# Norms applied by channel, rows of 1/std by TensorE and through DRAM, output by channel: an image-patch block on one NeuronCore

## The chip, the cores and the metric

One NeuronCore of a Trainium2 chip runs the whole program. The metric is the time of one execution on the device in microseconds (us); a lower one is better.

## The reference

64 images of 3 x 224 x 224 are cut into 14 x 14 patches of 16 x 16 x 3 pixels: 196 tokens each, 768 values a token. Everything is fp32. Cut to what matters (`ln` is the norm without learned factors, `(x - mean) / sqrt(var + 1e-5)`):

```python
h = patches @ W.T + b + pos                       # 196 tokens x 256 channels an image
n = ln(h)                                         # the first norm
s = causal((n @ qk) @ n.T / 16)
h = h + softmax(s) @ (n @ ov)
n = ln(h)                                         # the second norm
p = shift_by_one_token(n)                         # a zero token in front
r = sigmoid((mu_r * n + (1 - mu_r) * p) @ W_r)
k = (mu_k * n + (1 - mu_k) * p) @ W_k
out = h + r * (relu(k) ** 2 @ W_v)
```

## The kernel before, in words

**Tiles.** The images go in 32 pairs. A pair has 392 tokens, held in one of two layouts. In the channel layout a tile is [128, 2, 392]: channels in the partitions, in two halves of 128, and tokens in the free dimension. In the token layout it is [98, 4, 256]: 98 tokens in the partitions, four blocks (two of each image), channels in the free dimension. Each fp32 operand of a matmul is split in a high part (a copy to the fp32r type) and a low part (the rest), and each product is three matmuls, high x high, high x low and low x high (`three_pass`, lines 643 to 647). So behind each tile come a copy on ScalarE (L311) and a subtraction on VectorE (L452) or GpSimd (L269, L281).

**Stages of a pair**, over four steps of the program:
1. Embedding (`embed`, psZ), 36 matmuls of 392 columns; ScalarE adds the bias and writes hT by channel (L322).
2. hT is transposed by TensorE into the token layout, h (`turned_back`, L686, eight transposes). VectorE takes the statistics of h per token (L464 to L480), GpSimd raises the variance to the power -1/2 and forms the shift (L275, L278), and ScalarE and VectorE normalise two blocks each, since mean and 1/std are columns in this layout (L328, L487). `turned` (L678) brings the result xn back by channel, eight transposes more, into psX.
3. q by channel, values by token, scores; VectorE masks the scores and takes their maxima (L624), ScalarE Exp; six transposes of the weights (L743), attention (psW), and VectorE adds it to h: h2 (L555), by token.
4. The second norm likewise, on h2: statistics, xn2, eight transposes (psY), copied into x2T with one free column ahead, so that the shift by a token is a shift by a column. VectorE forms dif (L594), xr and xk (L585). Projections with W_r (tanh in place of the sigmoid), W_k (relu on ScalarE, product on VectorE, L572) and W_v. VectorE makes gate = (tanh + 1) * product (L634) by channel.
5. gate is transposed back by token (`turned_back`, eight transposes, y5), VectorE adds half of it to h2: res (L535), which SP stores to DRAM, rows of 256 channels.

**Order.** Each engine has a fixed list of work for a step, written out by hand, and the steps overlap pairs: step s has the embedding of pair s + 1, stages 2 and 3 of pair s (Exp's transposes and attention in step s + 1), the projections of pair s - 2 and the store of pair s - 3. Two steps are a loop's body; the first five and the last ones are written out. In a step TensorE does, in this order: the transposes of P, hT and gate; attention; W_r; the first half of the embedding; W_k; the transposes of xn; a part of the embedding; q; the transposes of xn2; values; scores; the rest of the embedding; W_v. `keep_warm` adds transposes of the identity that nobody reads, 146 in all: 28 ahead of the first embedding and the rest in steps 1, 2, 32 and 33 (the table WARM). PSUM has four tensors of two banks each: psX, psW, psY, psZ. SP's queue loads the pixels and stores the result; ScalarE's queue loads the weights.

Of the kernel before, what the change touches and what calls it, by code (L numbers as in the profile page):

```python
# [6 lines left out]
F32 = mybir.dt.float32  # L27
# [7 lines left out]
T = G * G  # L35
# [10 lines left out]
UNROLL = 2  # L46
PEELED = 5
LOOPED = (STEPS - 2 - PEELED) // UNROLL * UNROLL
LAST = 3
# [3 lines left out]
WARM = {(0, "Z"): 28, (1, "X6"): 12, (2, "X6"): 16, (STEPS, "Y5"): 6, (STEPS, "X6"): 6, (STEPS, "X7"): 8,  # L53
        (STEPS, "Y2"): 30, (STEPS, "Y4"): 8, (STEPS + 1, "Y5"): 22, (STEPS + 1, "Y3"): 10}


Z_PLAN = {"X1": [], "Y3r": [(0, range(PC))], "X2": [(1, range(3))], "X4": [(1, range(3, PC))]}

Z_PLANS = {0: {"X1": [(0, range(PC)), (1, (0,))], "Y3r": [], "X2": [(1, (1, 2))], "X4": [(1, range(3, PC))]},
           1: {"X1": [(0, range(PC))], "Y3r": [(1, (0,))], "X2": [(1, (1, 2))], "X4": [(1, range(3, PC))]}}  # L60
# [14 lines left out]


def due(count):

    return not isinstance(count, int) or count > 0


def live(s):

    if s.base is not None:
        return True, True, True, True, True
    k = s.off
    return k + 1 < STEPS, k < STEPS, 1 <= k <= STEPS, 2 <= k <= STEPS + 1, 3 <= k <= STEPS + 2


def mixes(X, xr, xk):  # L90

    return (xr, xk) if X else (xk, xr)


def block_kernel(nc, x, Wp, b, qk, ov, Wr, Wk, Wv, mu_r, mu_k, pos, out):
    with ExitStack() as ctx:
# [10 lines left out]
        ident = sb("ident", [128, 128])  # L107
        mask_f = sb("mask_f", [TT, 2, TT])
# [5 lines left out]
        raw_p = sb("raw_p", [128, PC, D])  # L114
        WpH, WpL = sb("WpH", [128, PC, D], F32R), sb("WpL", [128, PC, D], F32R)
        raw = [sb(f"raw_{n}", [128, DC, D]) for n in ("qk", "ov", "Wr", "Wk", "Wv")]
# [5 lines left out]
        mix_weights = list(zip(raw, (qkH, ovH, WrH, WkH, WvH), (qkL, ovL, WrL, WkL, WvL)))  # L122


        pix = [sb(f"pix{k}", [128, PC, PAIR]) for k in range(2)]
        patH, patL = sb("patH", [128, PC, PAIR], F32R), sb("patL", [128, PC, PAIR], F32R)
        hT = sb("hT", [128, DC, PAIR])

        h = [sb(f"h{k}", [TT, 4, D]) for k in range(2)]
        xn = sb("xn", [TT, 4, D])  # L130
# [6 lines left out]

        xn2 = sb("xn2", [TT, 4, D])
        x2T = sb("x2T", [128, DC, 2, T + 1])
        dif = sb("dif", [128, DC, PAIR])  # L140
# [6 lines left out]
        res = [sb(f"res{k}", [TT, 4, D]) for k in range(2)]  # L147
# [3 lines left out]
        neg_mean2 = {v: sb(f"neg_mean2{v}", [TT, 4]) for v in "XY"}  # L151
        m2_eps = {v: sb(f"m2_eps{v}", [TT, 4]) for v in "XY"}
        var_eps = {v: sb(f"var_eps{v}", [TT, 4]) for v in "XY"}
        neg_mean = {v: sb(f"neg_mean{v}", [TT, 4]) for v in "XY"}
        rstd = {v: sb(f"rstd{v}", [TT, 4]) for v in "XY"}
        shift = {v: sb(f"shift{v}", [TT, 4]) for v in "XY"}
        neg_max = sb("neg_max", [TT, 2, 2])
        masked = sb("masked", [TT, 2, 3 * TT])
        top = sb("top", [TT, 2])
        row_sum = sb("row_sum", [TT, 2, 2])  # L160
        row_inv = sb("row_inv", [TT, 2, 2])

        psX, psW, psY, psZ = ps("psX"), ps("psW"), ps("psY"), ps("psZ")


# [6 lines left out]
        s_zero = sem("x2T_zeroed")  # L172
        s_bias = sem("bias_summed")
        s_wph, s_wpl = sem("wp_high"), sem("wp_low")
        s_wh, s_wl = sem("weights_high"), sem("weights_low")
        s_pix = [sem(f"pix_loaded{k}") for k in range(2)]
        s_zh, s_zl = sem("patches_high"), sem("patches_low")
        s_zl_pool = sem("patches_low_by_pool")
        s_zp, s_ze = sem("embed_pe"), sem("embedded")
        s_x1, s_x2, s_x3, s_x4, s_x5, s_x6, s_x7 = (sem(f"x{k}_pe") for k in range(1, 8))  # L180
        s_h = sem("h_in_token_layout")
# [4 lines left out]
        s_shift = {v: sem(f"shift_done{v}") for v in "XY"}  # L186
# [18 lines left out]
        block = ctx.enter_context(nc.Block())  # L205

        def schedule(eng, prologue, step):

            prologue()
            for s in range(PEELED):  # L210
                step(At(s), s)
# [659 lines left out]
```

## Time and profile before

| | |
|---|---|
| median of 3 runs | 877.6 us (877.58 to 877.63) |
| the profiled execution, its own time | 877.85 us |
| its span, from the first to the last instruction | 876.1 us |
| granted TensorE clock, mean | 0.997 |
| TensorE matmuls | 6162, of which 146 are warm-up transposes |
| DMA | 53.84 MB in 19643 packets |

The times are device microseconds. The profile is of one execution. PE is TensorE's matmuls, PEld its weight loads, DVE VectorE, ACT ScalarE, POOL GpSimd, SP SyncE; L12 is line 12 of the kernel. Matmuls are pipelined: one lasts about twice as long as the distance from its start to the next one's, so what a matmul costs is read from start to start.

### The profile page before, as it was taken

The page shows a single profiled execution, that of the slowest core. Times are in us where ns is not written, and L with a number is a line of the kernel's source. Part 1 is how long each engine was busy: PE and PEld are TensorE (multiplying, and loading weights), DVE is VectorE, ACT ScalarE, POOL GpSimd, SP SyncE. Part 2 cuts the span into 40 slices and gives each one's busy share as a digit, 9 for nine tenths or more (in the row PEclk, how much of TensorE's full clock was granted, in tenths as well). Part 3 has the DMA queues.
Part 4 walks back from the last instruction along what each step waited for, and adds up shares of the span by engine and source line. Part 5 has one row for each costly group of instructions (what it writes and reads, how often), then busy time and mean ns, then how long its engine had stood idle before and what let it go on. Part 6 is the DMA issues. An engine that isn't in the chain of part 4 may idle for free.

```text
span 876.1 us, 17904 instructions
## 1 busy us (share of the span) xinstructions
PE 856.1 (98%) x6162; PEld 837.7 (96%) x6162; DVE 699.1 (80%) x1968; ACT 547.6 (63%) x1257; POOL 349.3 (40%) x355
## 2 busy tenths in 40 slices
PE   7799999999999999999999999999999999999997
PEld 7789999999999999999999999999999999999897
DVE  4477788788888888888788878878888888887875
ACT  5456666765666766666676665676566676666642
POOL 2133444444344444344444344444434444534331
PEclk9999999999999999999999999999999999999999
DMA  7100222210222210122211122221022221110001
GB/s 261 56 17 41 74 74 76 74 49 26 73 73 73 73 55 23 69 73 73 73 63 36 48 73 73 73 73 55 18 73 73 73 73 55 25 68 20 19 19 38
DMA packets 19643, 53.84 MB, mean 61 GB/s; under 512 B 1696, under 2 KB 14240, under 8 KB 15648
## 3 DMA queue, kind: packets, MB, share of 16 engines
q1 hardware_dynamic: 18464, 51.39, 17.2%
q10 hardware_dynamic: 1152, 2.10, 0.7%
q8 instruction: 16, 0.26, 0.1%
q14 instruction: 11, 0.09, 0.0%
HBM read 40.64 MB, written 12.85 MB: 61 GB/s over the span
## 4 chain that ended last, share of the span: by engine, by line
PE 94%; ACT 2%; issue 1%; POOL 1%; DVE 1%; DMA 1%; DVEq 0%; ACTq 0%; POOLq 0%
PE psY L645 8%; PE psZ L645 8%; PE psY L647 8%; PE psY L646 8%; PE psZ L646 7%; PE psZ L647 7%; PE psW L645 6%; PE psW L647 6%; PE psW L646 6%; PE psX L645 5%; PE psX L646 5%; PE psX L647 5%; PE psY L686 3%; PE psX L686 3%; PE psY L678 3%; PE psX L678 2%
## 5 line engine op out<-in xcount | busy, mean ns | idle before, releaser
L645 PE MATMUL psZ<-patH,WpH 128*128 128x392 f32 x384 | 135.3, 352 | 3.2 <-DVE patL L452 2.6
L646 PE MATMUL psZ<-patL,WpH 128*128 128x392 f32 x384 | 131.4, 342 | 0.0
L647 PE MATMUL psZ<-patH,WpL 128*128 128x392 f32 x384 | 130.9, 341 | 0.0
L269 POOL TENSOR_TENSOR patL<-pix,patH 128x784 fp32r<-128x784 f32 x32 | 67.3, 2102 | 149.1 <-ACT patH L311 149.1
L281 POOL TENSOR_TENSOR xrL<-xr,xrH 128x392 fp32r<-128x392 f32 x64 | 80.1, 1272 | 98.5 <-ACT xrH L311 98.5
L452 DVE TENSOR_TENSOR patL<-pix,patH 128x784 fp32r<-128x784 f32 x64 | 101.4, 1585 | 20.4 <-ACT patH L311 20.3
L328 ACT ACTIVATE xn<-h,shiftX,rstdX 98x256 f32<-98x256 f32 x64 | 35.0, 595 | 96.0 <-POOL shiftX L278 96.0
L281 POOL TENSOR_TENSOR kkL<-kk,kkH 128x392 fp32r<-128x392 f32 x60 | 60.7, 1033 | 57.2 <-ACT kkH L311 57.2
L645 PEld LDWEIGHTS psZ<-patH,WpH 128*128 128x128 f32 x384 | 72.3, 188 | 4.8 <-issue 3.5
L311 ACT ACTIVATE patH<-pix 128x784 fp32r<-128x784 f32 x96 | 75.5, 858 | 0.0
L275 POOL TENSOR_TENSOR rstdY<-var_epsY,minus_half 98x4 f32<-98x4 f32 x32 | 32.2, 1007 | 104.4 <-DVE var_epsY L480 104.4
L645 PE MATMUL psW<-ovH,xnTH 128*98 128x256 f32 x256 | 73.7, 288 | 0.0
L646 PEld LDWEIGHTS psZ<-patL,WpH 128*128 128x128 f32 x384 | 72.5, 189 | 0.0
L647 PEld LDWEIGHTS psZ<-patH,WpL 128*128 128x128 f32 x384 | 72.4, 188 | 0.0
L647 PE MATMUL psW<-ovH,xnTL 128*98 128x256 f32 x256 | 71.8, 281 | 0.0
L646 PE MATMUL psW<-ovL,xnTH 128*98 128x256 f32 x256 | 71.8, 280 | 0.0
L452 DVE TENSOR_TENSOR qL<-psX,qH 128x392 fp32r<-128x392 f32 x64 | 33.3, 562 | 48.1 <-ACT qH L311 48.1
L634 DVE SCALAR_TENSOR_TENSOR gate<-gate,psY 128x392 f32<-128x392 f32 x64 | 35.9, 563 | 44.8 <-PE psY L647 44.8
L275 POOL TENSOR_TENSOR rstdX<-var_epsX,minus_half 98x4 f32<-98x4 f32 x32 | 33.8, 1057 | 94.8 <-DVE var_epsX L480 94.8
L322 ACT ACTIVATE hT<-psZ,bias 128x392 f32<-128x392 f32 x64 | 37.1, 580 | 52.6 <-PE psZ L647 52.6
L389 ACT ACTIVATE gate<-psY 128x392 f32<-128x392 f32 x62 | 30.9, 498 | 57.9 <-PE psY L647 57.9
L645 PE MATMUL psX<-xnTH,qH 128*98 128x98 f32 (+1 forms) x256 | 64.4, 252 | 0.0
(130 smaller groups left out, 2858.0 us busy)
## 6 DMA issues: line engine op xcount, KB each, us to landing
pix<-in_x SPq DMA_DIRECT2D x31, 1176.0 KB, 5.1
out<-res SPq DMA_DIRECT2D x32, 392.0 KB
pix<-in_x SPq DMA_DIRECT2D x3, 392.0 KB, 6.0
raw_p<-in_L_tok_W ACTq DMA_DIRECT2D x3, 256.0 KB, 5.4
raw_qk<-in_L_attn_qk ACTq DMA_DIRECT2D x1, 256.0 KB, 6.3
raw_ov<-in_L_attn_ov ACTq DMA_DIRECT2D x1, 256.0 KB, 6.4
raw_Wr<-in_L_ffn_W_r ACTq DMA_DIRECT2D x1, 256.0 KB, 6.6
raw_Wk<-in_L_ffn_W_k ACTq DMA_DIRECT2D x1, 256.0 KB, 6.8
```

The source lines that it names most:

```text
L269: pool.tensor_tensor(patL[:, 2:4, :], pix[k % 2][:, 2:4, :], patH[:, 2:4, :].bitcast(F32), ALU.subtract).then_inc(s_zl_pool, 1)
L275: pool.tensor_tensor(rstd[v][:], var_eps[v][:], minus_half[:], ALU.pow).then_inc(s_rstd[v], 1)
L281: return pool.tensor_tensor(o[:, c, :], full[:, c, :], high[:, c, :].bitcast(F32), ALU.subtract)
L311: return act.activation(o, i, ACT.Copy)
L322: act.activation(hT[:, m, :], psZ[:, m, 0:PAIR], ACT.Identity, bias=bias[:, m:m + 1]).then_inc(s_ze, 1)
L452: return dve.tensor_tensor(o, full, high.bitcast(F32), ALU.subtract)
L634: dve.scalar_tensor_tensor(gate[:, c, :], gate[:, c, :], 1.0, psY[:, c, 0:PAIR], ALU.add, ALU.mult).then_inc(s_gated, 1)
L645: pe.matmul(o, lh, rh, start=first, stop=False)
L646: pe.matmul(o, lh, rl, start=False, stop=False)
L647: return pe.matmul(o, ll, rh, start=False, stop=last)
L678: mm = pe.transpose(o[:, c, t * TT:(t + 1) * TT], src[:, t, c * 128:(c + 1) * 128], ident[0:TT, 0:TT])
L686: mm = pe.transpose(o[0:TT, t // 2, (t % 2) * D + c * 128:(t % 2) * D + (c + 1) * 128], src[:, c, t * TT:(t + 1) * TT], ident[:])
```

## The change

The matmuls of the projections, the embedding, values, scores and attention keep their shapes and numbers. What is changed:

- The first norm is applied by channel. qk and ov are centred once in the prologue, so that the mean of h needs no subtraction (the rows of both lose their column means by way of four matmuls with a tile of 1/256; qk also loses its row means and takes in the factor 1/16). What is left is the factor 1/std of each token, along the free dimension. GpSimd makes it a column of [98, 4]; `row_x` transposes each column, read with stride zero as [98, 128], with four transposes, and gets the factor in all 128 partitions, in psB. VectorE multiplies hT by it (`xn`), into psB.
- For the second norm h2 itself is transposed, into psC (the free column ahead is there now), and copied as h2T. 1/std and shift of the pair (98 x 8 floats) go to DRAM and come back into all 128 partitions (`line_y`, `row_of_y`, SP's queue). VectorE multiplies and adds, in place in psC (`x2_scaled`, `x2_shifted`); both read rowY with a step of eight floats.
- The mix is mu * x + (1 - mu) * previous: ScalarE makes the second term (`previous_r`, `previous_k`), VectorE adds the first. The square of relu(k) is ScalarE's. W_v is halved at load.
- The result is formed by channel: GpSimd adds h2T to gate (`result`), SP stores gate, and the host reorders it. The transposes of gate and res are gone.
- Pairs spread over one step more, the tiles of patches are double, the order of every engine's work is new, loads of pixels are issued by ScalarE, and of the warm-up transposes only the first 28 stay.

The diff, cut to its core:

```diff
-        psX, psW, psY, psZ = ps("psX"), ps("psW"), ps("psY"), ps("psZ")
+        rowY = [sb(f"rowY{k}", [128, 2 * PAIR]) for k in range(2)]
+        lineY = nc.dram_tensor("lineY", (2, 2 * PAIR), F32, kind="Internal").ap()
+        psA, psB, psC, psD = ps("psA"), ps("psB"), ps("psC"), ps("psD")
+        def row_y(a, j):
+            return rowY[a.side()][:].rearrange("p (n j i h) -> p j i h n", j=2, i=2, h=2)[:, j]
...
         @block.sync
+            def line_y(a):
+                    sp.wait_ge(s_shift, a.times(1, 1))
+                    sp.dma_start(lineY[k].rearrange("(n t) -> n t", n=TT), rstdY_shift[:].rearrange("p j t -> p (j t)")
+                                 ).then_inc(s_line["Y"][k], 16)
+            def row_of_y(a):
+                    sp.wait_ge(s_line["Y"][k], a.times(8, 16 - 8 * k))
+                    sp.dma_start(rowY[k][:], lineY[k].partition_broadcast(128)).then_inc(s_row["Y"][k], 16)
+            def step(s):
+                store(s + -3)
+                line_y(s)
+                row_of_y(s)
...
         @block.gpsimd
+            def result(a, c):
+                    pool.wait_ge(s_gated, a.times(DC, c + 1))
+                    pool.tensor_tensor(gate[:, c, :], gate[:, c, :], h2T[a.side()][:, c, :], ALU.add
+                                       ).then_inc(s_sum, 1)
+            def step(s):
+                kk_low(s + -4, 0); kk_low(s + -4, 1)
+                patches_low(s + 2)
+                xk_low(s + -3, 0); xk_low(s + -3, 1)
+                result(s + -4, 0); result(s + -4, 1)
+                xr_low(s + -3, 0)
+                rstd_x(s + 1)
+                rstd_y(s + -1)
+                xr_low(s + -3, 1)
...
         @block.scalar
-            def normed(v, a, src, dst):
-                act.wait_ge(s_shift[v], a.times(1, 1))
-                for t in (0, 1):
-                    act.activation(dst[:, t, :], src[:, t, :], ACT.Identity,
-                                   bias=shift[v][:, t:t + 1], scale=rstd[v][:, t:t + 1]).then_inc(s_norm[v], 1)
+            def previous(a, c, rest, o, s_mixed, s_done):
+                    act.wait_ge(s_x2b, a.times(DC, c + 1))
+                    act.activation(by_image(o[:, c, :]), shifted(c)[:, :, 0:T], ACT.Copy, scale=rest[:, c:c + 1]
+                                   ).then_inc(s_done, 1)
+            def square(a, c):
+                    act.activation(kk[:, c, :], kk[:, c, :], ACT.Square).then_inc(s_kk, 1)
...
         @block.vector
-            def normed(v, a, src, dst):
-                dve.wait_ge(s_shift[v], a.times(1, 1))
-                for t in (2, 3):
-                    dve.tensor_scalar(dst[:, t, :], src[:, t, :], rstd[v][:, t:t + 1], shift[v][:, t:t + 1],
-                                      ALU.mult, ALU.add).then_inc(s_norm_dve[v], 1)
+            def xn(a, c):
+                    dve.wait_ge(s_row["X"], a.times(1, 1))
+                    dve.tensor_tensor(normed(c), hT[k][:, c, :], normed(1), ALU.mult).then_inc(s_xn, 1)
+            def x2_scaled(a, c):
+                    dve.wait_ge(s_row["Y"][k], a.times(8, 16 - 8 * k))
+                    dve.wait_ge(s_h2T, a.times(DC, c + 1))
+                    tokens = by_image_block(shifted(c)[:, :, 1:T + 1])
+                    dve.tensor_tensor(tokens, tokens, row_y(a, 0), ALU.mult).then_inc(s_x2a, 1)
+            def x2_shifted(a, c):
+                    dve.tensor_tensor(tokens, tokens, row_y(a, 1), ALU.add).then_inc(s_x2b, 1)
+            def step(s):
+                maxima(s + -1, 0); maxima(s + -1, 1)
+                variance("X", s); variance("Y", s + -2)
+                values_low(s + -1, 0); values_low(s + -1, 1)
+                inverse(s + -1)
+                x2_shifted(s + -3, 0)
+                turned_low(s + -1, 0)
+                x2_scaled(s + -3, 1)
+                xn(s, 0)
+                x2_shifted(s + -3, 1)
+                xn(s, 1)
+                turned_low(s + -1, 1)
+                xn_low(s, 0); xn_low(s, 1)
+                patches(s + 2, 0)
+                second_h(s + -1, 0)
+                mix_k(s + -3, 0); mix_k(s + -3, 1)
+                second_h(s + -1, 1)
+                mix_r(s + -3, 0)
+                statistics_y(s + -1, 0)
+                gated(s + -4, 0)
+                q_low(s, 0)
+                gated(s + -4, 1)
+                statistics_y(s + -1, 1)
+                q_low(s, 1)
+                mix_r(s + -3, 1)
+                statistics_x(s + 1, 0); statistics_x(s + 1, 1)
+                x2_scaled(s + -2, 0)
+                patches(s + 2, 2)
...
         @block.tensor
-                    turned(psX, xn, s_x2)
...
-                    turned(psY, xn2, s_y2)
...
-                    y5()
+            def row_x(a):
+                    pe.wait_ge(s_rstd["X"], a.times(1, 1))
+                    freed(pe, (a + -1, s_vl, 2, 2), (a + -1, s_ql, DC, 2), (a + -1, s_xnl, DC, 2))
+                    for t in range(4):
+                        mm = pe.transpose(normed(1)[:, t * TT:(t + 1) * TT], rstdX[:, t:t + 1].to_broadcast([TT, 128]),
+                                          ident[0:TT, 0:TT])
+            def turn_h2(a, c):
+                    for t in range(4):
+                        mm = pe.transpose(o, h2[a.side()][:, t, c * 128:(c + 1) * 128], ident[0:TT, 0:TT])
+            def step(s):
+                turn_h2(s + -3, 1)
+                turn_exp(s + -1, 1)
+                row_x(s)
+                embeds(s + 1, 1, range(3), ()); embeds(s + 1, 1, range(3, PC), ())
+                attention(s + -1, 0)
+                project_r(s + -4, 0)
+                attention(s + -1, 1)
+                project_q(s, 0)
+                project_r(s + -4, 1)
+                project_kv(s + -4, 0); project_kv(s + -4, 1)
+                project_q(s, 1)
+                by_token(s + 1, 0)
+                turn_h2(s + -2, 0)
+                by_token(s + 1, 1)
+                project_k(s + -3, 0)
+                values(s, 0)
+                scores(s, 0); scores(s, 1)
+                values(s, 1)
+                project_k(s + -3, 1)
+                embeds(s + 2, 0, range(3), (0, 1))
+                turn_exp(s, 0)
+                embeds(s + 2, 0, range(3, PC), (2,))
```

`freed` waits until whoever used the PSUM bank last has read it. `mixed` is VectorE's `mu * x + previous`; `by_token` transposes hT.

## Rows read from the trace of the kernel before

**Rows 1.** The page, part 1: busy us (share of the span) and instructions by engine.

```profile
PE 856.1 (98%) x6162; PEld 837.7 (96%) x6162; DVE 699.1 (80%) x1968; ACT 547.6 (63%) x1257; POOL 349.3 (40%) x355
```

**Rows 2.** Busy time by stage: stretch, length, each engine's busy us (instructions), clock, DMA share, GB/s.

```profile
0.00:27.02 27.02, 18.08 (x93) 16.41 (x94) 12.85 (x24) 12.23 (x19) 7.84 (x13) 1.00 0.60 212
27.02:91.91 64.89, 61.34 (x443) 58.57 (x444) 43.97 (x132) 37.83 (x91) 19.22 (x20) 0.97 0.14 47
91.91:819.31 727.40, 727.40 (x5267) 716.02 (x5265) 604.16 (x1708) 473.62 (x1093) 309.76 (x308) 1.00 0.17 60
...
870.40:876.10 5.70, 1.08 (x8) 0.83 (x8) 1.42 (x3) 0.00 (x0) 0.00 (x0) 0.85 0.23 70
```

**Rows 3.** The chain of waits: start us, us, what; transposes of hT, steps 3 and 31.

```profile
91.91 0.87 PE psX L686 x8
...
819.31 0.88 PE psX L686 x8
```

**Rows 4.** Timeline of PE in a steady step: start us, us, engine, line, out<-in, count.

```profile
403.42 1.04 PE L686 MATMUL psX<-ident,hT 128*98 128x128 f32 x8
404.29 1.04 PE L686 MATMUL psY<-ident,gate 128*98 128x128 f32 x8
405.09 0.36 PE L645 MATMUL psW<-VH,PTH 98*98 98x256 f32 x1
...
414.62 0.34 PE L647 MATMUL psY<-xkH,WkL 128*128 128x392 f32 x1
414.81 0.84 PE L678 MATMUL psX<-ident,xn 98*128 98x98 f32 x8
415.43 0.42 PE L645 MATMUL psZ<-patH,WpH 128*128 128x392 f32 x1
```

**Rows 5.** Groups of DVE by line and shape: busy us, mean ns, idle before, releaser.

```profile
L535 DVE SCALAR_TENSOR_TENSOR res<-psY,h 98x512 f32<-98x512 f32 x64 | 41.2, 686 | 13.4 <-PE psY L686 13.4
...
L572 DVE TENSOR_TENSOR kk<-psY,kk 128x392 f32<-128x392 f32 x64 | 33.3, 559 | 2.7 <-ACT kk L401 2.7
L594 DVE TENSOR_TENSOR dif<-x2T 128x392 f32<-128x392 f32 x64 | 33.2, 561 | 1.3 <-ACT x2T L311 1.3
L452 DVE TENSOR_TENSOR xnTL<-psX,xnTH 128x392 fp32r<-128x392 f32 x64 | 33.0, 557 | 2.5 <-ACT xnTH L311 2.5
...
L487 DVE TENSOR_SCALAR xn<-h,rstdY,shiftY 98x256 f32<-98x256 f32 x64 | 23.6, 412 | 15.9 <-POOL shiftY L278 15.9
```

**Rows 6.** Timelines of DVE and POOL in one steady step: the low parts of the patches.

```profile
406.13 0.96 DVE L452 TENSOR_TENSOR patL<-pix,patH 128x784 fp32r<-128x784 f32 x1
407.41 2.25 DVE L452 TENSOR_TENSOR patL<-pix,patH 128x784 fp32r<-128x784 f32 x1 [0.31 <-ACT patH L311]
...
406.71 2.12 POOL L269 TENSOR_TENSOR patL<-pix,patH 128x784 fp32r<-128x784 f32 x1 [3.98 <-ACT patH L311]
```

**Rows 7.** Groups of ACT and POOL by line and shape.

```profile
L322 ACT ACTIVATE hT<-psZ,bias 128x392 f32<-128x392 f32 x64 | 37.1, 580 | 52.6 <-PE psZ L647 52.6
L328 ACT ACTIVATE xn<-h,shiftY,rstdY 98x256 f32<-98x256 f32 x64 | 35.0, 595 | 37.9 <-POOL shiftY L278 37.8
...
L311 ACT ACTIVATE kkH<-kk 128x392 fp32r<-128x392 f32 x64 | 32.1, 531 | 5.2 <-DVE kk L572 3.3
...
L281 POOL TENSOR_TENSOR kkL<-kk,kkH 128x392 fp32r<-128x392 f32 x60 | 60.7, 1033 | 57.2 <-ACT kkH L311 57.2
```

**Rows 8.** Timelines of the beginning and of the end.

```profile
22.95 2.61 POOL L275 TENSOR_TENSOR rstdX<-var_epsX,minus_half 98x4 f32<-98x4 f32 x1 [2.85 <-DVE var_epsX L480]
...
28.05 0.53 PE L646 MATMUL psZ<-patL,WpH 128*128 128x392 f32 x1
...
869.96 0.56 DVE L634 SCALAR_TENSOR_TENSOR gate<-gate,psY 128x392 f32<-128x392 f32 x1 [0.52 <-PE psY L647]
...
872.65 0.32 SPq L244 DMA_DIRECT2D out<-res  x1
```

**Rows 9.** The transfers: issue, KB each, median us to landing; the slowest small load.

```profile
pos_s<-in_pos SPq DMA_DIRECT2D x1, 1.0 KB, 6.1
```

More of the change, by code:

```diff
@@ L209, in schedule, with freed, pair_number @@
             prologue()
-            for s in range(PEELED):
-                step(At(s), s)
+            for s in range(FIRST, PEELED):
+                step(At(s))
             with eng.Fori(0, LOOPED, UNROLL) as base:
                 for j in range(UNROLL):
-                    step(At(PEELED + j, base), PEELED + j)
-            for s in range(PEELED + LOOPED, STEPS + LAST):
-                step(At(s), s)
+                    step(At(PEELED + j, base))
+            for s in range(PEELED + LOOPED, LAST + 1):
+                step(At(s))
+        def freed(eng, *users):
+            for a, s_read, per_pair, count in users:
+                if a.exists():
+                    eng.wait_ge(s_read, a.times(per_pair, count))
+                    return
+        def pair_number(a):
+            n = a.times(1)
+            if a.base is not None:
+                n = nc.s_assert_within(n, 0, STEPS - 1, skip_runtime_bounds_check_because=
+                                       "the loop's steps are at least 4 from either end")
+            return n
         @block.sync
@@ new lines, in low, with xr_low, xk_low, kk_low @@
+            def low(a, c, s_high, full, high, o, s_done):
+                if a.exists():
+                    pool.wait_ge(s_high, a.times(DC, c + 1))
+                    pool.tensor_tensor(o[:, c, :], full[:, c, :], high[:, c, :].bitcast(F32), ALU.subtract
+                                       ).then_inc(s_done, 1)
+            def xr_low(a, c):
+                low(a, c, s_xrh, xr, xrH, xrL, s_xrl)
+            def xk_low(a, c):
+                low(a, c, s_xkh, xk, xkH, xkL, s_xkl)
+            def kk_low(a, c):
+                low(a, c, s_kkh, kk, kkH, kkL, s_kkl)
@@ new lines, in tanh, with relu @@
+            def tanh(a, c):
+                if a.exists():
+                    if c == 0 and due(a.times(8)):
+                        k = (a.off - 1) % 2
+                        act.wait_ge(s_out[k], (a + -1).times(8, 16 - 8 * k))
+                    act.wait_ge(s_r, a.times(DC, c + 1))
+                    act.activation(gate[:, c, :], psD[:, c, 0:PAIR], ACT.Tanh, scale=0.5).then_inc(s_tanh, 1)
+            def relu(a, c):
+                if a.exists():
+                    if due(a.times(DC, c - 1)):
+                        act.wait_ge(s_kkl, a.times(DC, c - 1))
+                    act.wait_ge(s_k, a.times(DC, c + 1))
+                    act.activation(kk[:, c, :], psA[:, c, 0:PAIR], ACT.Relu).then_inc(s_relu, 1)
@@ L483, in normed @@
[L483 to L493 removed]
+                k = a.side()
@@ L707, in keep_warm @@
-            def keep_warm(k, phase):
-                bank = psW if 0 < k < STEPS else psZ
-                for _ in range(WARM.get((k, phase), 0)):
-                    pe.transpose(bank[:, 0, 0:128], ident[:], ident[:])
+                    if c // 2 in lows and (c % 2 == 0 or c == chunks[0]):
+                        pe.wait_ge(s_zl[c // 2], a.times(1, 1))
+                    mm = three_pass(psD[:, m, 0:PAIR], (WpH[:, c, e], WpL[:, c, e]),
+                                    (patH[a.side()][:, c, :], patL[a.side()][:, c, :]), c == 0, c == PC - 1)
```

1053 lines of the change are left out of this document (554 added, 499 removed).

## The prediction, made blind

> **What bounds the kernel now.** I read the page's first part, then the busy time by stage. TensorE (PE) is busy 98% of the span, VectorE (DVE) 80%, ScalarE (ACT) 63%, GpSimd (POOL) 40% [rows 1]. By stage the answer is sharper: from 91.91 to 819.31 us PE is busy 727.40 of 727.40 us at the full clock (2.4 GHz, shown as 1.00), while DVE has 604.16, ACT 473.62 and POOL 309.76 us [rows 2]. So in the steady stage every wait ends before PE needs it, and only PE's own work counts. The chain of waits shows the same instruction group, the transposes of hT, at 91.91 (step 3) and 819.31 us (step 31) [rows 3]: 28 steps, 25.98 us each. Thirty-two pairs are then 831.4 us of PE work; the other 44.7 us of the span (876.1) are fill and drain.
>
> **PE, steady step.** The eight transposes of hT take 0.87 us start to start, the eight of gate 0.80 us up to the next matmul, the eight of xn (98 columns) 0.62 us [rows 4]. The change
> - drops the transposes of gate (output leaves by channel): -0.80 us;
> - drops those of the first xn: -0.62 us;
> - transposes h2 in place of the second xn: the same shape, 0;
> - adds row_x: four transposes of a 98x1 column read with stride zero into 98x128. Nearest row: xn's, same shape, 0.62/8 = 0.08 each, 0.31 us. Upper bound hT's 0.11 each, 0.44; lower bound nothing saved further, 0.31. I take 0.31.
>
> Blocks of transposes between matmuls number three in a step before and three after, so what a change between the two kinds costs stays. Projections, values, scores, attention, embedding keep count and shape. Sum -1.11 us: 24.87 us a step, 795.8 us for 32 pairs, if PE still waits for nothing.
>
> **DVE** has 604.16/28 = 21.6 us a step [rows 2]. Gone: half of both norms (4 x 0.37 = 1.5), kk's product 1.04, res 1.29, dif 1.04, two small ones 0.16: -5.0. Added: two products xn and four x2 instructions in PSUM (scaled, shifted), each like xnTL, 33.0/64 = 0.52: +3.1 [rows 5]. Net 19.7 of 24.87 us. Two unknowns. First, patL takes 0.96 us alone and 2.25 us beside POOL's subtraction [rows 6]; POOL gets busier, so both of a step's two may meet it: +1.3. The new DVE instructions read one operand from PSUM, as xnTL does, which keeps its 0.52. Second, the row of Y is read with a step of eight elements (32 bytes), which no row shows. Bounds: nothing (0.52), or the factor of the most hindered read here, 2.25/0.96 = 2.3, so 1.2 us: +2.7 us over four. I take nothing for the sum, since 23.7 us, with both at their ends, still fits 24.87.
>
> **ACT** 16.9 us [rows 2]: norms -2.2, Square 2 x 0.50 like kkH, previous 4 x 0.58 like hT (a column operand): +3.3 [rows 7]; with the pixel load now issued here, 0.3 as SP takes for one [rows 8], it has 18.3 us. **POOL** 11.1: shiftX -0.2, result 2 x 1.03 to 1.27 like kkL: 13.2 us. Neither bounds.
>
> **Waits that replace others.** I walked one step in issue order with these durations (a matmul of 392 columns 0.18 us start to start, 414.62 to 414.81 [rows 4]; six of them, one project call, 1.07), PE's start of the step as 0. Where PE could stop: (a) turn_exp of image 0 behind scores, 4 us of PE work between, against some 2 us of maxima and Exp; (b) row_x at 0.8, with 1/std ready at about -2.3; (c) project_q at 7.6 against xnL at 4.9; (d) project_kv at 9.7 against kkL at 7.8; (e) project_k at 14.2 against xkL at 12.0; (f) scores at 16.6 against qL at 14; (g) the next embedding at 21.2, which needs maxima (about 19.7) to free psD; (h) project_r's bank at 8.6 against hT copied at 7.3. Smallest margins 1.3 to 1.5 us (g, h). SP's queue: the store of a pair stands ahead of line_y and row_of_y, but its result is ready 8 us before them; both DMAs land at worst in 6.1 us each as the smallest load does [rows 9], 12 us, where 18 us lie between shift and x2_scaled. ACT's queue: the load waits for patL of the step before, long done. POOL: rstd_y's wait for the last line holds xr_low, which PE needs some 6 us later. Cover for all this is the other stages' PE work; it is gone only in fill and drain.
>
> **Fill.** By the counts (6.4 us for the 36 embedding matmuls, steps 0 to 2 of 15, 18.6 and 25 us) PE had 65 us of work until 91.91, so 27 us were lost [rows 2]. After: 1/std of pair 0 still comes at 25.6 us, POOL's first power taking 2.61 us from 22.95 [rows 8]; the weights' centring (some 3 us of DVE) lies beside it. By then PE has done 10.5 us: 15.2 lost. Matmuls behind the wait before ran 0.53 us instead of 0.34 [rows 8], at the level of 1.2 GHz; again some 2 us lost. Later steps have more work between producer and consumer than before (waits and warm-up transposes cost 11 us before: 64.9 less 54 of work); I allow 2. Together 19.
>
> **Drain.** One step more. From the last scores on, my walk gives 31.2 us of PE work and 5.7 us idle: 1.1 before attention, then 1.6 to 2 each time project_kv follows the last project_k, whose relu, Square, copy and subtraction take 4.1 us; 6. Behind the last matmul: gate 0.56, result 1.1, store 3.45 (872.65 to the end 876.1) [rows 8]: 5.2 us, where before it was 6.2 from the last matmul (about 869.9).
>
> Sum: 795.8 + 19 + 6 + 5.2 = 826 us of span. The profiled execution took 877.85 for its span of 876.1, 1.75 us around it: 828 us. The median of the runs, 877.6, is 0.25 lower, which I leave out. Forecast 828.
>
> **Rivals.**
> A, the edges cost more: all 118 warm-up transposes behind the prologue go (146 to 28), and the drain has gaps up to 2 us. For: the clock did fall behind the 4 us gap at 22.9; the last stretch shows 0.85 [rows 2]. Against: my gaps are half as long. If a third of fill and drain work runs at 1.2 GHz, 30 us of it cost 10 more: 838 us.
>
> B, strided reads, DVE comes late: strided rows at 1.2 us and slow patL make 23.7 us, and the margins of (g) and (h) are used up, as DVE also waits for h2T and row_x each step. PE then stands 0.5 to 1 us a step: 844 to 860. Against: DVE idles 4.4 us a step now without hurting PE.
> The Trainium skill, SBUF — State Buffer, section Door 1, says SBUF is read in lines of 16 bytes and each crossing to a new line is paid for, so that fp32 with a step over four elements is slow. Every element read from rowY lies in another line; by that rule B would hold, some 850 us. No row of this trace shows it.
>
> C, slower: the four x2 instructions take far longer than any bound, and DVE becomes the bound. It decides where DVE exceeds 26.5 us, since 32 x 26.5 + 30 + 1.75 = 880: with patL at its worst (21.0 us) each of the four must take 1.9 us instead of 0.52. At 2.3 us each: DVE 28.1 a step, 932 us. For: an unmeasured access pattern. Against: nothing in the trace is slowed over 2.3 times.
>
> D, it doesn't do what it says: PE waits return the 1.11 us a step, through the many bank releases now spelled out; 876 to 879. Little speaks for it.
>
> **Chances.** Forecast (819 to 834) 0.60, A 0.14, B 0.15, C 0.07, D 0.02, under 819 0.02. A measurement of this kernel tells some 0.2% (1.8 us) from no change. Range: it takes in A and nearly all of B, 819 to 856. Low end: row_x at 0.31, fill and drain 8 us better than walked. Faster 0.91, same 0.02, slower 0.07.
>
> **What would show it.** PE busy without gap over the steady stage, 24.9 us from one step's hT transposes to the next; 26 transposes a step, row_x's at 0.08 us; x2_scaled at 0.56 us in the rows by form (1.2 is B, above 1.9 C); waits of PE under 0.3 us a step; 1.2 GHz only around 26 us. Wrong: a PE wait on DVE or ACT that recurs in every step, or a granted clock under 0.97 for the whole.

## The result and the profile after

The changed kernel takes 819.4 us (median of 4 runs, 818.8 to 822.6) against 877.6 us (4 runs, 877.6 to 879.1): a ratio of 0.934, 95% interval 0.931 to 0.937. Forecast were 828 us, with a range of 819 to 856. The profiled execution took 818.8 us, of which 817.0 are its span.

The page of the changed kernel, part 1, to be read against [rows 1]:

```profile
PE 797.4 (98%) x5668; PEld 786.0 (96%) x5668; DVE 651.6 (80%) x1781; ACT 572.1 (70%) x1321; POOL 393.4 (48%) x394
```

Its busy time by stage, columns as in [rows 2]. The first two stretches are those of before; from 97.58 us step 4 runs, at 773.41 the last scores end.

```profile
0.00:27.02 27.02, 22.63 (x120) 20.61 (x120) 14.14 (x32) 12.65 (x19) 6.10 (x13) 1.00 0.75 257
27.02:91.91 64.89, 61.83 (x473) 60.84 (x474) 53.45 (x154) 41.75 (x95) 17.89 (x14) 1.00 0.20 70
...
97.58:773.41 675.83, 674.67 (x4844) 668.75 (x4843) 552.12 (x1512) 485.41 (x1128) 334.67 (x330) 1.00 0.22 76
773.41:811.40 37.99, 31.62 (x194) 29.59 (x193) 26.34 (x61) 29.30 (x70) 29.56 (x31) 1.00 0.14 54
811.40:817.00 5.60, 0.99 (x6) 0.66 (x4) 1.12 (x2) 0.00 (x0) 2.02 (x2) 0.89 0.18 72
```

And 26 steady steps, one window:

```profile
111.25:749.72 638.47, 638.47 (x4578) 633.39 (x4577) 520.61 (x1430) 457.89 (x1065) 315.30 (x311) 1.00 0.22 78
```

TensorE still has no idle time there, and a step takes 638.47/26 = 24.56 us where it took 25.98 [rows 3]. Thirty-two of them are 785.8 us, so 31.2 us of the span are fill and drain; the forecast had 795.8 and 30.2. The edges came out within 1 us; the steady step fell by 1.42 us instead of 1.11, and that is nearly the whole distance of 8.6 us between forecast and result. The median lies only 0.4 us above the low end of the range, and two of the four runs (818.8 us) lie below it. VectorE has 520.61/26 = 20.0 us a step (forecast 19.7), ScalarE 17.6 (18.3), GpSimd 12.1 (13.2).

Groups of VectorE and GpSimd by line and shape (busy us, mean ns | idle before):

```profile
L559 DVE TENSOR_TENSOR patL<-pix,patH 128x784 fp32r<-128x784 f32 x64 | 61.8, 965 | 3.4 <-ACT patH L348 3.4
L686 DVE TENSOR_TENSOR psC<-psC,rowY 128x392 f32<-128x392 f32 x64 | 60.7, 948 | 60.1 <-ACT h2T L348 60.0
L692 DVE TENSOR_TENSOR psC<-psC,rowY 128x392 f32<-128x392 f32 x64 | 59.3, 927 | 0.1
...
L559 DVE TENSOR_TENSOR xnTL<-psB,xnTH 128x392 fp32r<-128x392 f32 x64 | 33.1, 560 | 0.1
...
L327 POOL TENSOR_TENSOR gate<-gate,h2T 128x392 f32<-128x392 f32 x64 | 65.7, 1027 | 7.3 <-DVE gate L712 4.8
```

x2_scaled and x2_shifted (L686, L692) take 0.95 and 0.93 us, 1.7 times xnTL with as many elements; patL keeps 0.965, since none of the 64 began while GpSimd's subtraction ran. Five of them overlap it and began first, and in four of the five it is GpSimd's that is longer, 2.05 to 2.49 us where its median is 1.89:

```profile
28.34 0.96 DVE L559 TENSOR_TENSOR patL<-pix,patH 128x784 fp32r<-128x784 f32 x1
...
28.64 2.40 POOL L283 TENSOR_TENSOR patL<-pix,patH 128x784 fp32r<-128x784 f32 x1 [5.71 <-ACT patH L348]
```

The waits of TensorE in the whole span (us in total, times, longest):

```profile
PE psD L807 <- POOL xrL L312: 5.4, 3, 2.9
PE psA L961 <- POOL mask_f L275: 2.0, 1, 2.0
PE psB L807 <- DVE xnTL L559: 1.8, 1, 1.8
PE psA L807 <- DVE PTL L559: 1.6, 3, 0.7
PE psD L807 <- DVE patL L559: 1.5, 1, 1.5
PE psD L807 <- DVE neg_max L649: 1.2, 1, 1.2
```

None of them lies in the 26 steady steps.

### The profile page after: what moved, and what is told of

It is laid out like the page before. It is cut to its first block, busy times and chain, and to the rows that moved or that the text cites. A ratio compares the mean times of both kernels' runs of the same rounds, so it can differ in the third digit from the quotient of the medians.

```text
span 817.0 us, 18041 instructions
## 1 busy us (share of the span) xinstructions
PE 797.4 (98%) x5668; PEld 786.0 (96%) x5668; DVE 651.6 (80%) x1781; ACT 572.1 (70%) x1321; POOL 393.4 (48%) x394
## 4 chain that ended last, share of the span: by engine, by line
PE 92%; DVE 3%; POOL 1%; issue 1%; ACT 1%; DMA 1%; POOLq 0%; ACTq 0%; DVEq 0%
PE psD L807 14%; PE psD L809 14%; PE psD L808 13%; PE psA L807 8%; PE psA L808 8%; PE psA L809 8%; PE psB L807 6%; PE psB L809 6%; PE psB L808 6%; PE psD L845 3%; PE psC L927 2%; PE psA L902 2%; PE psB L855 1%; DMA gate<-in_L_tok_W 1%; DVE psB L620 0%
## 5 line engine op out<-in xcount | busy, mean ns | idle before, releaser
L807 PE MATMUL psD<-patH,WpH 128*128 128x392 f32 x384 | 136.8, 356 | 3.1 <-DVE patL L559 1.5
L809 PE MATMUL psD<-patH,WpL 128*128 128x392 f32 x384 | 130.9, 341 | 0.0
L808 PE MATMUL psD<-patL,WpH 128*128 128x392 f32 x384 | 130.7, 340 | 0.0
L686 DVE TENSOR_TENSOR psC<-psC,rowY 128x392 f32<-128x392 f32 x64 | 60.7, 948 | 60.1 <-ACT h2T L348 60.0
L807 PEld LDWEIGHTS psD<-patH,WpH 128*128 128x128 f32 x384 | 72.1, 188 | 4.4 <-issue 2.2
L808 PEld LDWEIGHTS psD<-patL,WpH 128*128 128x128 f32 x384 | 72.4, 188 | 0.0
L807 PE MATMUL psB<-ovH,xnTH 128*98 128x256 f32 x256 | 72.1, 282 | 0.0
L809 PEld LDWEIGHTS psD<-patH,WpL 128*128 128x128 f32 x384 | 72.0, 188 | 0.0
L808 PE MATMUL psB<-ovL,xnTH 128*98 128x256 f32 x256 | 71.6, 280 | 0.0
L809 PE MATMUL psB<-ovH,xnTL 128*98 128x256 f32 x256 | 71.5, 279 | 0.0
L327 POOL TENSOR_TENSOR gate<-gate,h2T 128x392 f32<-128x392 f32 x64 | 65.7, 1027 | 7.3 <-DVE gate L712 4.8
```

What stands on the lines that cost most here:

```text
L327: pool.tensor_tensor(gate[:, c, :], gate[:, c, :], h2T[a.side()][:, c, :], ALU.add).then_inc(s_sum, 1)
L686: dve.tensor_tensor(tokens, tokens, row_y(a, 0), ALU.mult).then_inc(s_x2a, 1)
L807: pe.matmul(o, lh, rh, start=first, stop=False)
L808: pe.matmul(o, lh, rl, start=False, stop=False)
L809: return pe.matmul(o, ll, rh, start=False, stop=last)
```

## The experiments

Times are medians; each run was compared with the kernel before on the same chip (877.9 to 878.1 us), and the ratio is against that.

**1. What the strided row costs.** The changed kernel, the row read at unit stride (its entries meet the wrong tokens; nothing is left out):

```diff
-            return rowY[a.side()][:].rearrange("p (n j i h) -> p j i h n", j=2, i=2, h=2)[:, j]
+            return rowY[a.side()][:].rearrange("p (j i h n) -> p j i h n", j=2, i=2, h=2)[:, j]
```

> The changed kernel with x2_scaled and x2_shifted reading the row of Y at unit stride instead of every eighth element; the row's entries then meet the wrong tokens, no work is left out. My theory (TensorE alone sets the steady step; a late VectorE is covered): the four instructions fall from about 0.94 us to about 0.56 us (as xnTL), VectorE's busy time falls by 128 x 0.38 = 49 us, the step stays at 24.56 us, and the total moves by 0 to -1.5 us, out of fill and drain alone. Rival B (the strided reads make VectorE late): the step shortens by 0.3 us or more, the total by 10 us or more.

Measured: 817.8 us, ratio 0.931 (0.929 to 0.932). Its two groups and its 26 steady steps:

```profile
L686 DVE TENSOR_TENSOR psC<-psC,rowY 128x392 f32<-128x392 f32 x64 | 36.7, 574 | 61.2 <-ACT h2T L348 61.1
L692 DVE TENSOR_TENSOR psC<-psC,rowY 128x392 f32<-128x392 f32 x64 | 35.8, 559 | 0.1
```

```profile
111.25:749.72 638.47, 638.47 (x4578) 633.38 (x4577) 486.12 (x1430) 456.53 (x1065) 315.66 (x311) 1.00 0.22 78
```

The stride costs 0.37 us an instruction, 34.5 us of VectorE in this window, and the step does not move at all: the window holds the same 4578 matmuls. What is won, 1.7 us between the medians, lies outside the steady steps; it is hardly clear of noise, since the intervals of the two ratios touch. The rival falls.

**2. How much VectorE may still take.** One or two more strided products ahead of each x2_shifted, into a tile that nobody reads:

```diff
+                    dve.tensor_tensor(by_image_block(by_image(spare[0][:])), tokens, row_y(a, 0), ALU.add)
                     dve.tensor_tensor(tokens, tokens, row_y(a, 1), ALU.add).then_inc(s_x2b, 1)
```

> The changed kernel with one more strided VectorE product before each x2_shifted, into a tile that nobody reads: two more a step, +1.9 us of VectorE (20.0 to 21.9 us of a step of 24.56). If the margins that I walked (1.3 to 1.5 us at the narrowest, with VectorE's idle time behind them) are right, about 1 us of it passes into TensorE waits at most: step 24.6 to 25.0, total +1 to +15 us. If VectorE is free of any part in the path: total +0 to +1 us. If VectorE were already the bound: +1.9 x 31 = +59 us.

> The same with two more before each x2_shifted: +3.7 us of VectorE a step, 23.7 us in all, the very load at which the prediction's text said both that it still fits the step and (rival B) that TensorE would stand 0.5 to 1 us a step. Fits: total within +3 us. Rival B: step 25.1 to 25.6, total +16 to +32 us. VectorE the bound from the first us: +115 us.

Measured: 826.5 us, ratio 0.941 (0.940 to 0.943), and 847.7 us, ratio 0.965 (0.963 to 0.966). With two instructions more a step, 1.9 us by their lengths, the steady step stays at 24.56; the 7 us are all at the edges. With four more, 3.7 us by their lengths, the step is 25.0 us, just short of the 25.1 that rival B wanted, and the total 28 us more, within its 16 to 32. The lengths of VectorE's instructions overlap by some 0.08 us each, so its busy time grows by less: from 20.0 to 21.6 and to 23.1 us a step. The window of the second, and its waits of TensorE within it:

```profile
111.25:749.72 638.47, 634.52 (x4505) 621.00 (x4504) 590.40 (x1516) 449.52 (x1049) 311.09 (x309) 1.00 0.22 78
```

```profile
PE psD L810 <- ACT hT L376: 2.8, 13, 0.3
```

Here TensorE waits for the copy of hT to release psD, ahead of the second half of project_r, which is margin (h) of the prediction. The row shows a quarter of it: from start to start, the half of q ahead of that place takes 1.33 and 1.45 us in two steps of the trace, instead of 1.07, and the half of project_r 1.18. TensorE loses 0.44 us a step, about 31 x 0.44 = 14 us, and as much again at the edges, where the granted clock is 0.82 in the last stretch:

```profile
774.00:830.00 56.00, 46.73 (x256) 44.49 (x257) 47.29 (x98) 32.34 (x76) 28.84 (x30) 0.82 0.13 44
```

So the margin is between 1.5 and 3.1 us of VectorE's busy time, not 4.5 as the difference of the busy times would have it.

**3. The way through DRAM.** The load of rowY done twice in a row:

```diff
+                    sp.dma_start(rowY[k][:], lineY[k].partition_broadcast(128)).then_inc(s_extra[k], 16)
+                    sp.wait_ge(s_extra[k], a.times(8, 16 - 8 * k))
                     sp.dma_start(rowY[k][:], lineY[k].partition_broadcast(128)).then_inc(s_row["Y"][k], 16)
```

> The changed kernel with the load of the row of Y done twice, one after the other, so that it lands about 3.3 us later and SP's queue holds one wait more. My theory (18 us lie between shift and x2_scaled in the steady step): step unchanged, total +0 to +3 us from the drain, where the last row is wanted some 2 us after it has landed. Rival (the row through DRAM is on the path): step +3 us, total +90 us.

Measured: 819.9 us, ratio 0.9335 (0.932 to 0.935), the step 24.56. The trip is hidden, as walked.

**4. What gate's transposes cost where they were.** The kernel before without them; res takes h2 in gate's place, so the channel mixing is missing from the output:

```diff
                     pe.wait_ge(s_gated, w.times(DC, DC))
-                    turned_back(psY, gate, s_y5)
...
-                        dve.wait_ge(s_y5, w.times(2, j + 1))
+                        dve.wait_ge(s_gated, w.times(DC, DC))
```

> The kernel before without the eight transposes of gate; res adds half of h2 in the place of gate, so the result leaves out the channel mixing; VectorE's instruction keeps its size. The prediction's term: -0.80 us a step, 32 x 0.80 = -25.6 us, and the steady step 25.18. If the distance from the first of them to the next matmul is not what they cost (the shorter row of transposes also changes its head and tail): -0.87 us, -28 us. If another wait takes their place: under -20 us.

Measured: 870.8 us, ratio 0.992 (0.990 to 0.993): 7.3 us less, far under the 20 that I had named as the sign of another wait. TensorE in the same phase of a step (start us, us, ..., idle before and releaser):

```profile
426.36 0.75 PE L742 MATMUL psW<-ident,P 98*98 98x98 f32 x6
426.95 1.04 PE L686 MATMUL psX<-ident,hT 128*98 128x128 f32 x8
428.25 0.33 PE L645 MATMUL psW<-VH,PTH 98*98 98x256 f32 x1 [0.26 <-DVE PTL L452]
```

and its waits from 91.91 to 800 us:

```profile
PE psW L645 <- DVE PTL L452: 7.0, 28, 0.3
PE psY L678 <- DVE kk L572: 2.4, 12, 0.2
```

Attention now starts 1.30 us behind the start of the transposes of hT, which take 0.87 [rows 4]: it waits 0.43 us for the low part of P's transposes, in each of 28 steps. A second wait grew, of the transposes of xn2 for VectorE's product kk: they start 0.45 and 0.54 us behind the last matmul of q, in turn, where it is 0.24 and 0.33 in the kernel before (experiment 5). The two make 0.64 us. The step is 25.78 us instead of 25.98. In the old order gate's transposes stood in the gaps of these chains; taking them out alone gives back 0.20 of 0.87 us. The changed kernel has 3.3 us of embedding between the last of P's transposes and attention, and the transposes of h2 wait for no kk; there eight transposes cost their full 0.87 us (experiment 6).

**5. A wait that busy time does not show.** The kernel before, the square formed without reading psY (the same value), so that the transposes of xn2, which overwrite psY, wait for relu alone:

```diff
-                        dve.tensor_tensor(kk[:, c, :], psY[:, c, 0:PAIR], kk[:, c, :], ALU.mult).then_inc(s_kk, 1)
+                        dve.tensor_tensor(kk[:, c, :], kk[:, c, :], kk[:, c, :], ALU.mult).then_inc(s_kk, 1)
...
-                        pe.wait_ge(s_kk, v.times(2, 2))
+                        pe.wait_ge(s_relu, v.times(2, 2))
```

> The kernel before with the square of relu(k) formed as relu times relu in SBUF, so that the transposes of xn2 wait for relu and no longer for VectorE's product; the value is the same. Theory: in each step of before TensorE stood some 0.15 us ahead of the transposes of xn2, a wait for that product which the busy time does not show, since the modelled ends of pipelined matmuls run over it: step 25.98 to about 25.83, total -4 to -5 us. Rival: the transposes were only slow to start behind matmuls of 392 columns: no change.

Measured: 874.2 us, ratio 0.9955 (0.994 to 0.997); the step 25.86 us. The last matmul of q and the transposes of xn2, first in the kernel before,

```profile
419.08 0.34 PE L647 MATMUL psX<-xnTH,qkL 128*128 128x392 f32 x1
419.41 0.87 PE L678 MATMUL psY<-ident,xn 98*128 98x98 f32 x8
```

then here:

```profile
417.28 0.34 PE L647 MATMUL psX<-xnTH,qkL 128*128 128x392 f32 x1
417.47 0.84 PE L678 MATMUL psY<-ident,xn 98*128 98x98 f32 x8
```

0.33 us from start to start against 0.19: a matmul of 0.34 us covers with its modelled end a wait of 0.14, so the stage read as 727.40 of 727.40 us busy [rows 2] though it held a wait in every step. In the kernel before the distance is 0.33 and 0.24 us in turn, here 0.18 in every step: waits of 0.15 and 0.06, 0.11 a step on average, as the step says (25.98 to 25.86). The changed kernel has no such wait, since its square is ScalarE's and reads kk.

**6. The price of a transpose.** Eight more, of the shape of gate's and never read, in one block ahead of q's first half, or one ahead of each of eight half projections:

```diff
+                for _ in range(unread):
+                    pe.transpose(o[0:TT, m, 0:128], ident[:, 0:TT], ident[:])
```

> The changed kernel with eight more transposes of the shape of gate's (128x98 into 98x128, of the identity, never read) in one block ahead of the first half of q. If they cost what gate's did by the prediction (0.10 each, 0.80 a step): +26 us. If the true price in a block is 0.109 each: +28 us. The step then 25.36 to 25.43.

> The same eight transposes, one ahead of each of the eight half projections (q, r, k, kv). If a transpose costs the same wherever it stands: +26 to +28 us, as in one block. If each change between matmul and transpose costs by itself: more, each 0.02 us of it adding 8 x 32 x 0.02 = 5 us. If a single one is cheaper, since it hides in the fill of the matmul behind it: under 20 us.

Measured: 847.5 us, ratio 0.965 (0.964 to 0.967), and 846.2 us, ratio 0.963 (0.962 to 0.965). The step is 25.43 us both times: 0.87 us for eight, 0.109 each, in a block and singly alike. So gate's transposes cost 0.87 and not 0.80, the distance from their first to the next matmul [rows 4]; the rest is a tail that a block leaves in the matmuls behind it. Behind the transposes of hT in the changed kernel the first matmul's successor comes 0.27 us after it (406.12 to 406.39) where 0.18 is usual:

```profile
405.76 0.60 PE L845 MATMUL psD<-ident,hT 128*98 128x128 f32 x4
406.12 0.43 PE L807 MATMUL psA<-xkH,WkH 128*128 128x392 f32 x1
406.39 0.34 PE L808 MATMUL psA<-xkL,WkH 128*128 128x392 f32 x1
```

**7. The warm-up transposes.** The kernel before without the 118 that the change drops:

```diff
-WARM = {(0, "Z"): 28, (1, "X6"): 12, (2, "X6"): 16, ...
+WARM = {(0, "Z"): 28}
```

> The kernel before with only the first 28 warm-up transposes, the 118 of steps 1, 2, 32 and 33 gone, as the changed kernel has it. Rival A of the prediction (they held the clock up; without them fill and drain run partly at 1.2 GHz): clock in the last steps falls to 0.9 or lower, total +4 to +10 us. Theory (the gaps of fill and drain are too short to lower the clock): total within +-2 us, and down by as much as 118 transposes delay work behind them, at most 118 x 0.06 = 7 us.

Measured, over 12 runs: 880.6 us, ratio 1.0017 (1.0005 to 1.0029). Its stretches in fill and drain:

```profile
27.02:91.91 64.89, 58.50 (x399) 56.32 (x400) 43.46 (x132) 36.79 (x84) 17.77 (x19) 0.92 0.11 38
...
850.00:860.00 10.00, 5.89 (x34) 4.87 (x32) 7.50 (x21) 6.20 (x13) 1.83 (x3) 1.00 0.01 2
860.00:870.00 10.00, 7.76 (x31) 7.51 (x32) 4.64 (x9) 2.44 (x5) 2.10 (x2) 0.66 0.13 40
```

Behind ten microseconds in which TensorE is busy for 5.89, the clock is 0.66 over the next ten, part of it at the 1.2 GHz level. The rival is right in its mechanism and below its size, which was 4 to 10 us: in the kernel before the warm-ups were worth 2.7 us by the medians and 1.5 by the ratio (0.4 to 2.5). The changed kernel, without them, loses to the clock in some of its executions: its runs of 818.8, 820.1 and 822.6 us have mean clocks of 1.000, 0.997 and 0.994. What 118 more would be worth to it was not tried.

**8. Another order in the last four steps.** VectorE adds the results, GpSimd does both low parts of xr at once, the last store goes in halves (the lists of the steps side by side, cut):

```diff
 # steps 32 to 35, GpSimd
                 xk_low(s + -3, 0); xk_low(s + -3, 1)
-                result(s + -4, 0); result(s + -4, 1)
                 xr_low(s + -3, 0)
-                rstd_y(s + -1)
                 xr_low(s + -3, 1)
+                rstd_y(s + -1)
 # steps 32 to 35, VectorE
                 gated(s + -4, 0)
+                mix_r(s + -3, 1)
+                result(s + -4, 0)
                 gated(s + -4, 1)
+                result(s + -4, 1)
```

> The changed kernel with another order in its last four steps alone (32 to 35), where no new pair comes in: the result of a pair is added by VectorE right behind gated, not by GpSimd; GpSimd then does both low parts of xr at once; the second low part of the last kk is VectorE's; the last variance is taken a step earlier; the last store goes out in two halves. Theory (after the last scores the end is set by GpSimd's queue, which does the low parts of xk, the result and the low parts of xr in a row, TensorE waiting 5.4 us for xrL, and by the 4.6 us behind the last matmul): the waits for xrL fall under 1 us and the last store starts 1 us sooner, total -4 to -6 us. Rival (the drain is a chain through VectorE and the row of the last pair, GpSimd only passes it on): another wait takes their place, total -1 us or less.

Measured: 819.9 us, ratio 0.933 (0.932 to 0.934): nothing gained, as the rival had it. The waits for xrL went, and others came, 5.0 us in all where there were 5.7. TensorE in its drain, then VectorE around the result:

```profile
787.75 0.44 PE L870 MATMUL psA<-xkH,WkH 128*128 128x392 f32 x1 [0.49 <-DVE gate L736]
793.90 0.45 PE L870 MATMUL psA<-kkH,WvH 128*128 128x392 f32 x1 [2.16 <-POOL kkL L320]
804.31 0.45 PE L870 MATMUL psA<-kkH,WvH 128*128 128x392 f32 x1 [1.20 <-POOL kkL L320]
809.23 0.45 PE L870 MATMUL psA<-xkH,WkH 128*128 128x392 f32 x1 [1.15 <-DVE gate L736]
```

```profile
785.90 1.31 DVE L742 TENSOR_TENSOR gate<-gate,h2T 128x392 f32<-128x392 f32 x1
...
787.73 0.57 DVE L742 TENSOR_TENSOR gate<-gate,h2T 128x392 f32<-128x392 f32 x1
```

The first of these ran beside GpSimd's xrL and took 1.31 us, the second 0.57. Both operands are in SBUF in both engines' instructions. The clock fell too, to 0.72 behind the gap at 793:

```profile
795.00:800.00 5.00, 5.00 (x24) 4.76 (x24) 4.42 (x7) 3.40 (x9) 3.00 (x4) 0.72 0.02 8
```

**9. The first steps, and both ends.** In step 0 xn goes ahead of the centring of ov and of the low part of qk; two of the three late weights are split in step 1:

```diff
                 if s.off == 0:
-                    for n in range(2):
-                        centre(n)
+                    centre(0)
...
+                if s.off == 0:
+                    centre(1)
+                    weight_low(1)
...
-                if s.off == 2:
-                    for n in range(2, 5):
+                for n in {1: (2, 3), 2: (4,)}.get(s.off if s.base is None else None, ()):
                         weight_low(n)
```

The second kernel adds the order of the last steps of experiment 8, changed in two places: gated(1) before the results, ScalarE's square_high(1) before previous_k.

> The changed kernel with two things moved in its first steps. In step 0 the first norm is applied before ov is centred and before the low part of qk, and q waits for the weights of qk alone: TensorE stood 1.75 us there for xnTL. In steps 1 and 2 the high and low parts of W_r and W_k are formed a step earlier than that of W_v, where all three stood ahead of the maxima of step 2, for which the embedding waited 1.2 us. Theory (both waits are VectorE's order alone): they fall under 0.5 us each, total -2 to -3 us. Rival (the first step waits for the copies of ScalarE or the clock, and the second for the transfer of pixels): total within +-0.5 us.

> The same, and the last steps of the earlier run, mended where it turned out to lose: VectorE forms the second half of gate before it adds results, which took 1.31 us beside GpSimd instead of 0.57 and held back the bank that W_k needs (waits of 0.5 and 1.15 us), and ScalarE rounds the second half of kk before previous_k (a wait of 2.2 us for kkL). Theory (the drain is a chain whose length is set by these orders): total 3 to 4 us under the run with the fill alone. Rival (the sum of the work on the path is what it is, or the clock falls with another gap): within 1 us of it.

Measured: 817.8 us, ratio 0.930 (0.929 to 0.932), and 816.1 us, ratio 0.929 (0.928 to 0.930). The two waits of the fill are gone, as expected. The fastest run fell from 818.8 to 816.1, the median by 1.6 only: four of the five runs have mean clocks of 0.998 or 0.999, and the profiled one, at 0.998, shows where it fell:

```profile
774.00:790.00 16.00, 12.44 (x78) 11.69 (x76) 14.83 (x34) 13.16 (x31) 12.46 (x14) 0.96 0.19 64
790.00:800.00 10.00, 9.03 (x49) 8.57 (x47) 6.01 (x9) 6.37 (x15) 7.42 (x8) 0.90 0.17 61
```

The mended drain missed its 3 to 4 us. TensorE's three longest waits in it, from its timeline behind 785 us:

```profile
785.60 0.45 PE L876 MATMUL psD<-xrH,WrH 128*128 128x392 f32 x1 [0.65 <-POOL xrL L320]
789.43 0.44 PE L876 MATMUL psA<-kkH,WvH 128*128 128x392 f32 x1 [1.41 <-POOL kkL L320]
...
796.97 0.45 PE L876 MATMUL psD<-xrH,WrH 128*128 128x392 f32 x1 [1.14 <-POOL xrL L320]
```

With five more (0.76, 0.41, 0.32, 0.26 and 0.26) they are 5.2 us, where the changed kernel waited 5.4 for xrL and 0.3 for kkL: the rival is right that the sum nearly stays. The fastest run with the fill alone took 816.1 us and the fastest here 816.0, so by the fastest runs the order gave nothing. But the longest gap is 1.41 us instead of 2.87, all five runs lie within 0.5 us (816.0 to 816.5) at clocks of 0.999 and 1.000, and the 1.7 us between the medians go with that. This version is faster than both kernels of the case.

## Why the prediction was right, point by point

- **The bound.** TensorE alone sets the steady step, before and after. Experiments 1 and 3 show it from both sides: 34.5 us less of VectorE, or one load more in SP's queue, change nothing in 26 steps. One thing was misread: "every wait ends before PE needs it". A wait of 0.15 and of 0.06 us in turn stood in the steps, under a busy share of 100% (experiment 5, 0.12 us off the step without it).
- **The mis-sized term: the steady step, -1.11 forecast, -1.42 measured.** Distances from start to start in the steady steps of both traces give: gate -0.87, of which 0.08 is a tail in the attention behind the block (taken as -0.80; experiment 6), the first xn -0.62 (as taken), row_x +0.28, 0.07 each (taken as 0.31), and the hidden wait -0.12 (not seen): -1.33. The last -0.09 is made of P's transposes, 0.45 in two blocks of three instead of 0.59 in one of six, and of small shifts of 0.03 to 0.09 either way in groups that stand behind a block. The prediction held that with three blocks before and after nothing changes there; the blocks are of 22, 8 and 8 transposes before, and of 12, 11 and 3 after, and what each of these differences is due to was not tried. Over 32 steps the 0.31 us are 10. The low end of the range was reasoned from cheaper edges; it was nearly reached by a cheaper step, so that the range held this result is in part luck.
- **The condition that the prediction did not name.** It removed gate's transposes at full price because the walk of the new order showed margins. Experiment 4 shows how much hung on that: by itself, in the old order, the same removal is worth 0.20 us a step, since two waits take its place.
- **VectorE.** 20.0 us against 19.7. The strided read, taken at 0.52 us between bounds of 0.52 and 1.2, is 0.94; patL's contention, allowed up to 1.3 more, did not come, and the one that the kernel before had went too (2.25 us once a step, now 0.96). The stride added 34.5/26 = 1.3 us a step and patL gave back about as much, neither in the sum: that 20.0 is so near 19.7 is luck. The sentence that 23.7 us "still fits" was wrong: experiment 2 puts on instructions of that length together (23.1 us by busy time) and loses 0.44 us a step. Had both unknowns been at their ends, rival B would have held, by that run at some 848 us, within its 844 to 860.
- **The strided read.** To read one in eight elements of a row is slow by the Trainium skill, SBUF — State Buffer, section Door 1. The measurement agrees, with 0.93 to 0.95 us against 0.56 to 0.57 at unit stride; what does not follow is a longer kernel, since VectorE is not the bound.
- **Fill.** 1/std came sooner than taken: the first power took 1.02 us (21.91 to 22.93) and not 2.61. But the centring that was put beside it lay on the path: the second half of the embedding behind row_x ended 1.75 us before xnTL was there, and q began at 28.52. Two more waits followed that the walk had lumped in "2 us": 1.2 for the maxima of step 2, and 0.3. The 2 us laid to matmuls at 1.2 GHz behind the first wait were not lost: the clock is 1.00 in both stretches up to 91.91. Experiment 9 removed the first two of the three.
- **Drain.** 5.7 us of idle walked, 6.2 found (5.4 for xrL, 0.5 for PTL, 0.3 for kkL). That the sum is so near is luck: the walk laid it to kk's chain ahead of project_kv, and it was xrL, behind the result in GpSimd's queue, ahead of project_r; and when experiment 8 took those waits away, others came. From the end of the last matmul (812.39) to the end of the span it is 4.6 us, forecast were 5.2: from the issue of the store (814.17) it took 2.8 us and not 3.45.
- **Rivals.** A: its mechanism is real (experiments 7 to 9), worth some 4 us at most between the runs here, and not 10. B and C fall with experiment 1, and experiment 2 shows what reserve B still had (two instructions more a step are covered, four are not). D is excluded by the step.

## What to carry to other kernels

Before an instruction is taken off the busiest engine at its full price, ask what the next one on that engine waits for: the same removal was worth 0.87 us a step in one order and 0.20 in another. A pipelined engine that reads as 100% busy can hold waits shorter than a matmul's modelled length; compare the distances from start to start with the same pair where nobody can wait. And an engine's idle time is not its reserve: 4.5 us were idle a step on VectorE, and between 1.5 and 3.1 could be used.

## What the runs showed of the hardware beyond that

- VectorE, fp32, one operand from PSUM and one from SBUF with a step of 32 bytes: 0.93 to 0.95 us for 392 elements, 1.7 times unit stride; no more than that.
- VectorE's sum of two SBUF tiles took 1.31 us begun beside GpSimd's subtraction and 0.57 without it, a factor of 2.3, the same as patL's 2.25 against 0.96 [rows 6]. The one that begins first keeps its time: patL's five overlaps in the changed kernel left VectorE's at 0.96 to 0.98 us, and GpSimd's took up to 2.49 where its median is 1.89. The Trainium skill, SBUF — State Buffer, section SBUF: two separate sides, has the two engines share one pair of ports, which a VectorE instruction with two inputs in SBUF needs; the rows agree in the sign. An addition moved from GpSimd to VectorE should therefore be put where GpSimd is idle.
- A transpose of 128 x 98 into 98 x 128 in fp32 costs TensorE 0.109 us, in a block of eight and singly alike; 98 columns out of a column read with stride zero cost 0.07.
- Transposes alone bring TensorE to the full clock. In the changed kernel it had run nothing but the 28 warm-up transposes (5.64 us from 1.96) when the second matmul of the embedding, at 9.35, took 0.34 us, the length at 2.4 GHz. Behind the same 28 the kernel of experiment 7 had a gap of 1.86 us, and its first embedding matmuls, from 9.18 us, took 0.53, the length at 1.2 GHz.
- GpSimd's first power took 2.61 us in the kernel before and 1.02 in the changed one, later ones 1.01 in both. What differs was not tried.
- Granted clock: behind a gap of 2.16 us it was 0.72 over five microseconds in one run (experiment 8), and it stayed at 1.00 behind one of 2.87 us in the changed kernel. The first kernel of experiment 9, with the same order there, has the same gap (2.88 us, up to 787.81), and its clock fell behind it: 0.90 from 790 to 800 us. So one gap of one order meets both outcomes, which is also how the runs of one kernel come to differ by up to 4 us. What decides between them is open.
